# Edges kept as 0 and -1 in a two-layer graph-attention kernel, and their conversion with two rows of keys in turns

### What does this kernel compute?

```python
# layer 0: attention in chunks of 256 keys, x is (8, 2048, 256), adj is (2048, 2048) int32, 4 heads of 64
scores = jnp.clip(einsum('bhnd,bhjcd->bhnjc', q, kc) / sqrt(64), -10.0, 10.0)
scores = jnp.where(mask == 0, -10.0, scores)          # mask = adj
attn = softmax(scores, axis=-1)                       # within each chunk
ctx = einsum('bhnjc,bhjcd->bhnd', attn, vc)
out = layernorm0(ctx @ Wo.T + bo + x) * gamma + beta
x = layernorm(x + out)
# layer 1: graph attention
Wh = (x @ W).reshape(8, 2048, 4, 64)
e = s_src[:, :, None, :] + s_dst[:, None, :, :]
e = where(e > 0, e, 0.2 * e)
e = where(adj != 0, e, -inf)
h_out = einsum('bijh,bjhd->bihd', softmax(e, axis=2), Wh)
x = layernorm(x + elu(h_out))
```

### What was edited?

`edge` becomes 0 or -1: the conversion is `(adj == 0) - 1` in place of `adj != 0`, still one VectorE instruction, and its pattern of addresses changes: query by query, the two rows of keys in turns, in the source (int32) and in the destination (bf16), in place of one row after the other. The clip's bound takes the other sign. In layer 1 the mask is `logical_and` in place of `min`, and the second mask `g + edge` in place of `g - edge`. TensorE multiplies `edge` with the y columns of `w` themselves, so the negated copies, their room in SBUF and GpSimd's 20 instructions fall away; TensorE waits for `w_hi` and `w_lo` instead.

```diff
-            def make_y(r):
-
-                _, kh, place_h = W_PIECES[r]
-                q = 2 * place_h + kh
-                tiles = slice(PT * kh, PT * kh + PT, 2 if q < WIDE_ALL else 1)
-                at = slice(y_at(q, 0), y_at(q, PT - 1) + 1)
-                pool.wait_ge(s_wh, r + 1)
-                nc.gpsimd.tensor_scalar(y_hi[:, at, :], w_hi[:, place_h, tiles, DV:DX], -1.0, 0.0,
-                                        ALU.mult, ALU.add).then_inc(s_yp, 1)
-                pool.wait_ge(s_wlo, r + 1)
-                nc.gpsimd.tensor_scalar(y_lo[:, at, :], w_lo[:, place_h, tiles, DV:DX], -1.0, 0.0,
-                                        ALU.mult, ALU.add).then_inc(s_yp, 1)
...
-                make_y(r)
...
                 if jt % PT == 0:
-                    pe.wait_ge(s_yp, 2 * r + 2)
+                    pe.wait_ge(s_wh, r + 1)
+                    pe.wait_ge(s_wlo, r + 1)
...
-                    for w, y in ((w_hi, y_hi), (w_lo, y_lo)):
-                        if both:
-                            last = nc.tensor.matmul(o[:, DV:DX], edge[:, jt, (t0 + t) * P:(t0 + t + 1) * P],
-                                                    y[:, y_at(q, jt), :], start=False, stop=False,
-                                                    skip_group_check=True)
-                        else:
-                            last = nc.tensor.matmul(o[:, DV:DX], n_bufs[:, made % 4, tok], w[:, h, jt, DV:DX],
-                                                    start=False, stop=False, skip_group_check=True)
+                    rest = edge[:, jt, (t0 + t) * P:(t0 + t + 1) * P] if both else n_bufs[:, made % 4, tok]
+                    for w in (w_hi, w_lo):
+                        last = nc.tensor.matmul(o[:, DV:DX], rest, w[:, h, jt, DV:DX],
+                                                start=False, stop=False, skip_group_check=True)
...
+            def in_turns(a):
+
+                return a.rearrange("p j n -> p n j")
+
             def make_edge(s):
                 g, c = divmod(s, NC)
                 dve.wait_ge(s_adj[s % 2], DMA * (s // 2 + 1))
-                nc.vector.tensor_scalar(edge[:, 2 * c:2 * c + 2, g * GROUP:(g + 1) * GROUP], adj_in[:, s % 2, :, :],
-                                        0.0, None, ALU.not_equal).then_inc(s_edge, 1)
+                nc.vector.tensor_scalar(in_turns(edge[:, 2 * c:2 * c + 2, g * GROUP:(g + 1) * GROUP]),
+                                        in_turns(adj_in[:, s % 2, :, :]), 0.0, 1.0, ALU.is_equal, ALU.subtract).then_inc(s_edge, 1)
...
-                                        2 * CLIP, -CLIP, ALU.mult, ALU.add).then_inc(s_ch, 1)
+                                        -2 * CLIP, -CLIP, ALU.mult, ALU.add).then_inc(s_ch, 1)
...
                 nc.vector.tensor_tensor(g_bufs[:, m % 4, 0:n * P], step_bufs[:, m % 4, 0:n * P], there,
-                                        ALU.min).then_inc(s_g, 1)
+                                        ALU.logical_and).then_inc(s_g, 1)
                 if not wide(p, jt):
                     dve.wait_ge(s_g, m + 1)
                     nc.vector.tensor_tensor(n_bufs[:, made % 4, 0:n * P], g_bufs[:, m % 4, 0:n * P], there,
-                                            ALU.subtract).then_inc(s_n, 1)
+                                            ALU.add).then_inc(s_n, 1)
```

More of the change, by code:

```diff
@@ L53 @@
 PT = NT // 2
-WIDE = PT // 2
-WIDE_ALL = PIECES // 2
-Y_TILES = WIDE_ALL * WIDE + (PIECES - WIDE_ALL) * PT
 DMA = 16
@@ L98, in narrow_before @@
     return sum(not wide(p, jt) for p, jt in SEQ[:m])
-def y_at(q, jt):
-    return q * WIDE + jt % PT // 2 if q < WIDE_ALL else WIDE_ALL * WIDE + (q - WIDE_ALL) * PT + jt % PT
 def side_jobs():
@@ L225, in build @@
                  "parts": 1024, "ctx": 2048}
-        sizes1 = {"w_hi": H * NT * DX // 2, "w_lo": H * NT * DX // 2, "y_hi": Y_TILES * DV // 2,
-                  "y_lo": Y_TILES * DV // 2, "steps": 2 * HALF, "g": 2 * HALF, "n": 2 * HALF,
+        sizes1 = {"w_hi": H * NT * DX // 2, "w_lo": H * NT * DX // 2, "steps": 2 * HALF, "g": 2 * HALF, "n": 2 * HALF,
                   "ctx1": NT * F, "prod_b": PT * DX}
@@ L256, in build @@
         w_lo = place["w_lo"].bitcast(F16).rearrange("p (h t d) -> p h t d", h=H, t=NT)
-        y_hi = place["y_hi"].bitcast(BF16).rearrange("p (t d) -> p t d", d=DV)
-        y_lo = place["y_lo"].bitcast(F16).rearrange("p (t d) -> p t d", d=DV)
         step_bufs = place["steps"].bitcast(BF16).rearrange("p (u n) -> p u n", u=4)
@@ L335, in build @@
         s_wlo = sem("w_low_made")
-        s_yp = sem("y_made")
         s_st = sem("steps_made")
@@ L834, in sums1 @@
                 h = W_PIECES[r][2]
-                q, made = 2 * h + jt // PT, narrow_before(m)
+                made = narrow_before(m)
                 both = wide(p, jt)
                 if jt % PT == 0:
-                    pe.wait_ge(s_yp, 2 * r + 2)
+                    pe.wait_ge(s_wh, r + 1)
+                    pe.wait_ge(s_wlo, r + 1)
                 pe.wait_ge(s_g, m + 1)
```

### What did one profiled run look like?

How to read it: one execution, slowest core, us unless ns; L and a number is a source line. 1 busy time by engine, 2 the same in 40 slices (tenths; PEclk the granted TensorE clock), 3 DMA queues, 4 the chain that set the end, 5 groups by cost and what they waited for, 6 DMA issues and landing times.

```text
span 616.0 us, 21533 instructions; the slowest of 8 cores (600.7 to 616.0 us)
## 1 busy us (share of the span) xinstructions
PE 515.4 (84%) x9166; PEld 425.8 (69%) x9166; DVE 511.6 (83%) x904; ACT 450.1 (73%) x907; POOL 346.9 (56%) x246
## 2 busy tenths in 40 slices
PE   4799798799778898988998886889777779997992
PEld 3577576567555666665786565788777679997992
DVE  1488789888989999899899983846999999996874
ACT  1387676688788987869977884457976678895694
POOL 0266455676988978889788985622755550000102
PEclk9899999999999999999999988879998998997997
DMA  7543725231223231232321005010130361310013
GB/s 187 136 89 99 161 78 137 60 116 36 70 71 104 75 99 37 72 98 78 104 64 42 3 1 103 3 36 2 31 43 3 37 156 19 38 23 17 4 38 102
DMA packets 32191, 41.13 MB, mean 67 GB/s; under 512 B 2592, under 2 KB 20704, under 8 KB 32096
## 3 DMA queue, kind: packets, MB, share of 16 engines
q1 hardware_dynamic: 31120, 38.97, 26.2%
q10 hardware_dynamic: 976, 0.79, 0.5%
HBM read 29.23 MB, written 4.23 MB: 54 GB/s over the span
## 4 chain that ended last, share of the span: by engine, by line
PE 33%; DVE 25%; ACT 17%; issue 13%; DMA 6%; SPq 3%; POOL 2%; DVEq 0%; ACTq 0%; POOLq 0%
PE ps L851 10%; DVE room L1293 8%; ACT room L936 6%; PE ps L804 6%; DVE room L1348 5%; PE ps L785 5%; PE ps L856 4%; ACT ps L970 4%; DMA room<-room 4%; ACT room L1022 2%; PE ps L686 2%; PE ps L728 2%; PE ps L860 2%; DVE room L1318 2%; DMA adj_in<-a_scratch 2%
## 5 line engine op out<-in xcount | busy, mean ns | idle before, releaser
L532 POOL TENSOR_TENSOR room<-room 128x1024 f16<-128x1024 f32 x112 | 219.5, 1969 | 96.5 <-ACT room L936 91.1
L936 ACT ACTIVATE room<-room,consts 128x1024 f32<-128x1024 f32 x128 | 148.2, 1157 | 66.8 <-DVE room L1293 65.9
L851 PE MATMUL ps<-room 128*128 128x130 bf16 (+3 forms) x2048 | 173.4, 216 | 27.5 <-DVE room L1348 14.5
L804 PEld LDWEIGHTS ps<-room 128*128 128x128 bf16 (+1 forms) x4096 | 139.3, 99 | 62.7 <-issue 43.6
L804 PE MATMUL ps<-room 128*128 128x65 bf16 (+1 forms) x4096 | 146.5, 195 | 32.3 <-DVE room L1318 26.9
L1022 ACT ACTIVATE room<-adj_in,b_step 128x1024 bf16<-128x1024 f32 (+1 forms) x144 | 142.0, 1043 | 40.3 <-DVE room L1348 34.1
L1293 DVE SCALAR_TENSOR_TENSOR room<-ps,clip_hi 128x1024 f32<-128x1024 f32 x128 | 154.8, 1210 | 11.3 <-PE ps L785 10.4
L851 PEld LDWEIGHTS ps<-room 128*128 128x128 bf16 x2048 | 132.4, 100 | 32.6 <-DVE room L1348 16.8
L785 PE MATMUL ps<-room 128*128 128x512 f16 x512 | 133.2, 383 | 10.4 <-DMA room<-room 10.4
L856 PE MATMUL ps<-room,edge 128*128 128x65 bf16 x1376 | 129.2, 197 | 3.1 <-issue 3.1
L1348 DVE TENSOR_TENSOR room<-room,edge 128x1024 bf16<-128x1024 bf16 (+1 forms) x144 | 106.6, 774 | 19.2 <-ACT room L1022 11.0
(11 more groups left out here) (125 smaller groups left out, 521.8 us busy)
## 6 DMA issues: line engine op xcount, KB each, us to landing
adj_in<-adjT SPq DMA_DIRECT2D x32, 512.0 KB, 3.9
room<-room SPq DMA_DIRECT2D x32, 128.0 KB, 2.4
adj_in<-a_scratch SPq DMA_DIRECT2D x8, 512.0 KB, 8.6
room<-room SPq DMA_DIRECT2D x32, 64.0 KB, 2.1
xk<-x SPq DMA_DIRECT2D x4, 512.0 KB, 4.2
x_scratch<-xk SPq DMA_DIRECT2D x4, 512.0 KB, 3.5
xt_wh<-x_scratch SPq DMA_DIRECT2D x1, 2048.0 KB, 10.9
xt_wh<-xT SPq DMA_DIRECT2D x3, 512.0 KB, 6.2
```

Source lines behind the costliest of these rows:

```text
L532: nc.gpsimd.tensor_tensor(probs_lo[:, k % LOWS, :, :], probs[:, k % PROBS, :, :], probs_hi[:, k % PROBS, :, :], ALU.subtract).then_inc(s_l ...
L804: last = nc.tensor.matmul(ps[:, 4 + k % 2, t * DV:t * DV + width], p[:, slot, j, t * P:t * P + P], v[:, c, h, j, :], start=(j == 0 and t = ...
L851: last = nc.tensor.matmul(o[:, 0:DX if both else DV], g_bufs[:, m % 4, tok], w[:, h, jt, 0:DX if both else DV], start=first, stop=False, s ...
L936: nc.scalar.activation(probs[:, k % PROBS, :, :], probs[:, k % PROBS, :, :], ACT.Exp, scale=0.125, bias=consts[:, 0:1]).then_inc(s_e0, 1)
```

### What were the times without the change?

| what | value |
|---|---|
| time, median of 3 runs | 614.71 us (610.95 to 616.3) |
| the profiled execution | 617.75 us, span of its slowest core 616.0 us |
| busy TensorE / VectorE / ScalarE / GpSimd | 84% / 83% / 73% / 56% of the span |
| chain that ended last | PE 33%, DVE 25%, ACT 17%, issue 13%, DMA 6%, POOL 2% |
| GpSimd's negated copies (L637, L640), all | 10 + 10 instructions, 624 to 1460 ns and 625 to 1056 ns each |
| TensorE's waits for them | one, of 0.9 us |

### Did it help?

The changed kernel takes 666.63 us (median of 4 runs, 664.49 to 668.04) against 613.98 us (4 runs, 610.95 to 616.3). The page after is of a span of 665.1 us on its slowest core, core 2.

The account below looks back on a forecast made before the run. The prediction took VectorE, the engine with least slack, to bound both layers. It summed 614.7 - 3 (layer 1) + 1 (conversion) to about 612.5 us, range 603 to 621 us.

Parts of the forecast that it names:

- The step on the rate of the conversion: Layer 0 conversion walking two rows in turns: unchanged if its rate holds; if halved, up to 0.55 us each, 18 us of VectorE.
- The step on the share that reaches the end: Roughly a third of any VectorE time reaches the end, nearly all of it in the dense slices of layer 1.
- half of 18 us: Strongest slower way: halved conversion rate with waits kept, 622 us if half the added VectorE time reaches the end.
- its three cases: Conversion: rate kept, no change; halved, plus 6 us; slower without GpSimd waits, minus 3 to plus 2 us; about equal weights.
- The step on layer 1: Without GpSimd's 20 copies, masks stretch 2 to 4 us less; with TensorE's wait, 3 us off the end.
- TensorE's one wait of 0.9 us for a copy: Layer 1: TensorE waited for a GpSimd copy only once; counted within the 3 us off the end.

### Why was the prediction wrong?

The prediction was 612.5 us, 603 to 621; the kernel took 666.63 us.

**Main cause.** The conversion of the adjacency to bf16 writes single 2-byte elements to two rows in turns, and such a write stream runs at a quarter of the rate: 2.74 us at best against 0.66 us, 3.10 us in the mean against 1.08 us. With 32 conversions that is 64.5 us more of VectorE in layer 0, where VectorE has little idle time, and the first mask of layer 1 came 53.3 us later in the mean of the cores. With the destination alone in turns the kernel took 673.57 us; with the source alone in turns 614.96 us; with two adjacent queries of a row before the other row, 611.31 us beside 615.25 us of the kernel before; with the conversion by rows, 621.31 us beside 624.76 us of the kernel before on the same chip.

**The step on the rate of the conversion, wrong.** The prediction named the new order of addresses, the walk over the two rows in turns, as its doubt and then bounded its price by the rate of another instruction: the clip's 1.21 us for as many elements, so at worst half the rate and 18 us of VectorE. No row showed a write in such a pattern, and nothing in the profile made 1.21 us a worst case. The cost was 64.5 us. An address pattern that no instruction of the trace uses has no price in that trace; the upper end of the range should have been open there.

The Trainium skill, "Vector Engine (DVE) Microarchitecture Reference", section "Measured stream behaviour on trn2", says that a port streams at its full rate only while consecutive elements come in runs of at least two adjacent 4-byte words on an 8-byte boundary, and gives 1.71 ns per column for a destination that hops at every 4-byte element against 1.054 ns for contiguous ones. For the write the trace agrees with the direction of that rule, 2.74 against 0.66 us; the sizes do not carry over to this instruction. From the ratio of the two figures one would estimate 0.66 times 1.6, about 1.07 us, and from 1.71 ns for each of 1024 columns 1.75 us; the trace has 2.74 us, for 2-byte elements, which that table does not hold. Runs of 4 bytes in the destination (two adjacent queries) should be slow by the rule, and took 0.69 us. Reads that change rows at every 4-byte element took 0.67 us, which agrees with the exception that the same section notes for one-source operations. The measurements decide.

**The step on the share that reaches the end, wrong too.** The prediction took VectorE's share of the chain, 25%, over its busy share, 83%, and let a third of any added VectorE time reach the end. Measured, 0.83 of the walk's added time reached the first mask of layer 1 in the mean of the cores, and 0.75 on the core with the highest clock. With extra conversions by rows in place of the walk the share was 0.94, at a lower clock of TensorE on all cores. The clock has a part in these shares: after the change two cores had a granted clock of 0.90 up to the first mask and lost 58.4 and 63.3 us, the other six had 0.95 to 0.96 and lost 50.8 us in the mean, 0.79 of 64.5 us. In a loop in which four engines hand tiles on in turn, the chain's share tells who held the last link in each moment, not what one more microsecond costs. The windows showed the latter: before, on core 4, VectorE was busy for 93 of the 100 us from 200 to 300:

```profile
200.00:300.00 100.00, 88.64 (x1497) 65.73 (x1496) 93.12 (x159) 85.22 (x219) 89.08 (x55) 1.00 0.29 80
```

With 93% busy, little of an added time can be hidden, whatever the chain says. Had the size been known and the third kept, the sum would have been 614.7 + 64.5 / 3 - 3, 633 us: already above 621 us, and 33 us short of the measured time. With the 53.3 us that did arrive it is 614.7 + 53.3 - 3, 665 us. The prediction's own sums are loose, too, by amounts that do not matter beside this: half of 18 us gives 614.7 + 9 - 3, 621 and not 622 us, its three cases weighed alike give nearer 2 than 1 us, and 614.7 - 3 + 1 is 612.7 us.

**The step on layer 1, wrong in its reason and open in its size.** The prediction took 3 us off layer 1, where GpSimd no longer makes negated copies and VectorE's masks were to be held up 2 to 4 us less. From the first mask to the end the cores took 222.6 us in the mean against 225.3 us, 2.7 us less, but cores differ by 7 us in one execution, and the same code took 221.6 to 226.5 us in the other kernels with the change. The masks hardly got cheaper: both mask lines together were busy for 137.7 us before and 136.7 us after on the pages' cores, and by durations for 142.8 and 141.9 us in the mean of the eight cores. The mask of 1.43 us that the prediction counts among the collisions with copies started at 431.92 us and ran beside two of GpSimd's products (from 431.32 and 432.77 us), which stay. The mask that ran beside a copy in 0.99 us now runs beside GpSimd's next product, which moved up into the gap, and takes longer. The timelines after, VectorE and GpSimd of core 2:

```profile
515.33 1.43 DVE L1327 TENSOR_TENSOR room<-room,edge 128x1024 bf16<-128x1024 bf16 x1
```

```profile
514.71 1.50 POOL L608 TENSOR_TENSOR room<-xt_wh,gat_x 128x520 f32<-128x520 f32 x1
```

Here the removed work let the engine's next work collide in its place. TensorE's one wait of 0.9 us for a copy did go. Whether a net gain of the whole kernel is left once the walk is harmless stays open: single runs with two and four adjacent queries of a row before the other row were 3.9 and 5.5 us under a single run of the kernel before, the median with the conversion by rows 3.4 us under that of the kernel before, and single runs and scattered medians do not settle it.

**What held.** `logical_and` and `+` in the masks cost what `min` and `-` did (the first mask 684 ns in the median, the second 691 ns at best, before and after), and the second operation in the conversion is free (657 ns at best by rows, against 662).

### What carries over to other kernels?

Before a write pattern is changed, look at how many adjacent bytes each step of it puts down: here single 2-byte elements cost four times the time, and 4 adjacent bytes next to nothing. Read the price of added work from the busy share of the engine in that stretch, not from its share of the chain: at 93% busy, 0.83 of the added time reached the end of the stage in the mean, and on no core less than 0.65, a lower clock included. And work taken off a side engine is worth only what its next instruction does not collide with.

### What did the runs show of the hardware beyond that?

- VectorE's fast conversion is stretched by GpSimd more than GpSimd by it. Counted over the 8 cores before, the 27 conversions beside no instruction of GpSimd took 0.66 to 0.70 us and the other 229 1.14 us in the mean, up to 2.32 us; GpSimd's low halves took 2.08 us in the mean where they overlapped a conversion by over 0.2 us, and 1.90 us elsewhere. The slow conversion reversed it in part: beside it the low halves took 3.07 us, elsewhere 1.92 us, and the conversion 3.14 us beside GpSimd against 2.77 us alone.
- After the change the granted clock of TensorE was lower in layer 0, and not alike on all cores: from 20 to 120 us it was 0.82 on core 2 and 0.93 on core 0 (0.93 and 0.97 before), between the two levels of 1.2 and 2.4 GHz, and their spans were 665.1 and 648.3 us. From 120 to 200 us TensorE of core 0 was busy for 60.5 us at a granted clock of 0.98, and before the change for 67.3 us at 1.00. To the first mask core 2, the slowest, lost 58.4 us and core 0 47.3 us. What of this is the clock's doing alone was not tried.
- Why a 2-byte write is slow when the next one goes elsewhere was not settled. The distance between the two rows in `edge`, 4096 bytes, was the same in all runs, so that no run shows whether another distance costs as much.
